# Moving the softmax division into the attention stage, scattering expert results by adding DMAs, and routing with one-hot products

## The chip, the cores and the metric

The kernel runs on one core of a Trainium2 chip. The metric is the device time of one execution, in microseconds; lower is better. Engines are named as in the profile: PE (TensorE), DVE (VectorE), ACT (ScalarE), POOL (GpSimd) and SP (SyncE, which only issues DMAs here).

## The reference

Two layers around one token stream `x` of 2 x 2048 tokens with 256 channels, all in fp32. Cut to what matters:

```python
x = x + _layernorm(rwkv_layer(_layernorm(x)))            # 1. RWKV time mix and channel mix
# 2. attention + mixture of experts
h = layernorm(x_in); q, k, v = h @ Wq, h @ Wk, h @ Wv    # 16 heads of 16 channels
attn = softmax(q k^T / 4)                                # 2048 x 2048 for each head and batch
x = x_in + (attn @ v) @ Wo
m = layernorm(x); probs = softmax(m @ Wg)                # 8 experts
wts, idx = top_k(probs, 2); wts = wts / wts.sum()
h1 = gelu(m @ W1[e] + b1[e]); ye = h1 @ W2[e] + b2[e]    # 256 -> 1024 -> 256 for each expert
out = x + sum_k wts[k] * ye[idx[k]]
# out is layer-normalised and added to what layer 2 was given
```

## The kernel before

Five stages follow each other, each a block of instructions for all engines; a block ends when every engine has ended.

1. `rwkv_phase` (to 601 us of the profiled execution) computes layer 1 and stores its result `X1`, the normalised `h1`, the values with a column of ones (`v_aug`) and q and k split into bf16 parts.
2. `attention_phase` works through 8 units (a batch and 4 heads) of 4 windows (512 queries each), 32 windows in all. A window has 16 steps over 128 keys. In each step PE computes 4 x 4 score products, adds four value products of the step before, and computes two "jobs" of the row maxima of the next window; ACT takes the exponential, DVE the maxima. Near the end of a window (step 13) the negated maxima are turned, copied by ACT (L1037) and put into rows of `q_stack` by four DMAs of SP (`neg_max`, L924); the next window's first scores (L988) wait for them. SP's queue is in order: at the head of a unit it issues all 24 loads of the next unit's `k_stack` and `q_stack`, then the `neg_max` of the unit's windows. At the stage's start SP also issues the loads of W1 and the biases (`beside.start`), then `neg_max(0)`, then a store of zeros over the 9 MB of expert slots (`beside.clear_slots`, L1783). ACT copies the sums of a window to `ctx_sums` (L1031) and POOL stores them undivided.
3. `route_phase` (8 chunks of 512 tokens): loads the row sums, takes their reciprocal, stores it and loads it again spread over rows; for each chunk loads contexts and reciprocals, scales (L1338), multiplies by Wo with half of the 128 rows zero (`project`, 16 products of 256 columns), adds (L1343), takes statistics, normalises (L1356), transposes, multiplies by Wg and takes the logits. Then softmax, `max` and `max_index` for the 32 groups of 128 tokens, counts for each expert, a prefix sum by two products (L1310), and from these the slot of each token's two choices and the expert of each of the 71 tiles of 128 slots (`eid`).
4. `scatter_phase`: 64 indirect DMAs of POOL (L1654) write the normalised tokens into slots; SP loads W2 meanwhile. Then `expert_phase`: for each tile j, SP loads 128 rows, PE transposes them (`turn_x`), `up` is 16 products, ACT takes gelu, `down` is 8 products; PE's order is up(j), turn_x(j+1), down(j-1). DVE copies the expert's W1 (L1617) and adds the bias (L1623); POOL stores y to its slots (L1525).
5. `combine_phase`: 8 steps, in each of which POOL gathers 8 blocks of 128 rows by indirect DMA (L1711), DVE forms the weighted sum, the statistics, the normalisation and the last sum.

An fp32 product counts as two instructions in the profile.

## Time and profile before

| | us |
|---|---|
| median of 3 runs (2878.78 to 2882.06) | 2880.56 |
| the profiled execution's own time | 2882.49 |
| its span, first to last instruction | 2880.8 |
| mean granted TensorE clock, of full speed | 0.92 |
| PE busy | 2427.5 (84%) |
| DVE busy | 1890.3 (66%) |
| ACT busy | 1703.4 (59%) |
| POOL busy | 433.1 (15%) |

Times in the rows below count from the span's first instruction. A group's "idle before" is the time in which its engine stood still ahead of it, with what ended the idle time. PEclk is the clock that TensorE was granted, in parts of full speed; 0.50 is 1.2 GHz and 1.00 is 2.4 GHz.

### The profile page before, as it was taken

How to read it: one execution, taken by the hardware profiler on the slowest of the kernel's cores; microseconds unless marked ns; L12 is line 12 of the kernel's file. 1: busy time of each engine (PE TensorE's matmuls, PEld its weight loads, DVE VectorE, ACT ScalarE, POOL GpSimd, SP SyncE). 2: the span in 40 equal slices, each digit the busy share in tenths (PEclk: the TensorE clock that was granted, in tenths of full speed). 3: DMA queues.
4: the chain of work that ended last, by engine and by line, in shares of the span. 5: the costliest groups of instructions: out<-in, count | busy, mean ns of one | idle time of the engine just before them, and what ended most of it. 6: DMA issues, size and time to landing. Idle time of an engine off the chain costs nothing. (4 is left out here: it accounts for less than half of the span.)

```text
span 2880.8 us, 52910 instructions
## 1 busy us (share of the span) xinstructions
PE 2427.5 (84%) x20034; PEld 1267.4 (44%) x20035; DVE 1890.3 (66%) x2468; ACT 1703.4 (59%) x3356; POOL 433.1 (15%) x520
## 2 busy tenths in 40 slices
PE   4699999738999999999999999995740899999930
PEld 2456666412222222222222222222640799999930
DVE  6688886348999999998999999970450222222226
ACT  4477775315888888888888888884110333333310
POOL 2122232130000000000000000000017111111146
PEclk8899999858999999999999999998865899999975
DMA  2022232287040120404031030003735111111136
GB/s 88 8 74 74 66 96 72 66 231 181 6 67 9 34 39 16 60 9 64 9 53 23 16 56 13 20 6 92 207 92 206 35 36 36 36 36 36 35 108 196
DMA packets 151643, 188.04 MB, mean 65 GB/s; under 512 B 14400, under 2 KB 121920, under 8 KB 151328
## 3 DMA queue, kind: packets, MB, share of 16 engines
q1 hardware_dynamic: 138768, 149.40, 20.4%
q0 software_dynamic: 12112, 34.49, 3.5%
q10 hardware_dynamic: 576, 1.57, 0.4%
q8 instruction: 128, 2.10, 0.3%
q14 instruction: 59, 0.48, 0.1%
HBM read 111.61 MB, written 73.40 MB: 64 GB/s over the span
## 5 line engine op out<-in xcount | busy, mean ns | idle before, releaser
L1066 DVE TENSOR_REDUCE part_max<-ps_scores 128x2 f32<-128x1024 f32 x1024 | 1205.5, 1221 | 137.0 <-PE ps_scores L971 109.4
L1050 ACT ACTIVATE probs<-ps_scores_t 128x512 f32<-128x512 f32 x2048 | 1106.5, 596 | 196.5 <-PE ps_scores_t L988 136.1
L988 PE MATMUL ps_scores_t<-q_stack,k_stack 99*32 99x512 bf16 (+1 forms) x8192 | 638.5, 384 | 15.6 <-DMA q_stack<-neg_max_rows 7.6
L1001 PE MATMUL ps_ctx<-probs,v_tiles 128*32 128x512 f32 x4096 | 535.5, 597 | 8.3 <-ACT probs L1050 7.1
L971 PE MATMUL ps_scores<-k_stack,q_stack 64*128 64x512 bf16 x2048 | 379.8, 396 | 53.1 <-DMA q_stack<-scr_parts 32.2
L988 PEld LDWEIGHTS ps_scores_t<-q_stack,k_stack 99*32 99x32 bf16 (+1 forms) x8192 | 189.0, 96 | 474.2 <-ACT probs L1050 288.7
L1582 ACT ACTIVATE xn<-e_xt,expert_vec 128x128 f32<-128x128 f32 x142 | 57.2, 453 | 418.1 <-PE e_xt L1534 418.1
L1544 PEld LDWEIGHTS e_up<-xn 128*128 128x128 f32 x2272 | 266.7, 193 | 6.1 <-DVE xn L1617 1.4
L1544 PE MATMUL e_up<-xn 128*128 128x128 f32 x2272 | 267.2, 277 | 2.0 <-ACT xn L1582 1.0
L971 PEld LDWEIGHTS ps_scores<-k_stack,q_stack 64*128 64x128 bf16 x2048 | 95.4, 93 | 381.3 <-issue 214.8
L1556 PE MATMUL e_down<-expert_w,xn 128*128 x1136 | 256.8, 380 | 0.0
L1623 DVE TENSOR_TENSOR xn<-e_down,expert_b 128x256 f32<-128x256 f32 x71 | 30.2, 425 | 337.2 <-PE e_down L1556 337.2
L1556 PEld LDWEIGHTS e_down<-expert_w,xn 128*128 128x128 f32 x1136 | 210.8, 191 | 25.3
L1001 PEld LDWEIGHTS ps_ctx<-probs,v_tiles 128*32 128x32 f32 x4096 | 97.5, 108 | 144.3 <-ACT probs L1050 97.9
L1593 ACT ACTIVATE xn<-e_up,xn 128x128 f32<-128x128 f32 x568 | 154.1, 394 | 2.9 <-PE e_up L1544 2.9
L1105 POOL TENSOR_TENSOR neg_max_parts<-neg_max,neg_max_parts 128x16 bf16<-128x16 f32 x32 | 6.7, 208 | 957.9 <-DVE neg_max L1072 957.9
L1525 POOL DMA_DIRECT2D scr_y_slots<-xn x71 | 83.8, 1180 | 438.6 <-DVE xn L1623 438.6
L677 PE MATMUL ps<-mixed,ffn_wk 128*128 128x512 f32 x256 | 116.5, 615 | 11.2 <-DVE mixed L281 11.2
L671 PE MATMUL ps<-ffn_wv,hidden 128*128 128x256 f32 x512 | 113.4, 383 | 4.8 <-ACT hidden L637 4.8
L1534 PE MATMUL e_xt<-xn 128*128 128x128 f32 x142 | 27.4, 275 | 100.2 <-DMA xn<-scr_x_slots 100.2
L1274 PE MATMUL r_ps<-r_wo,r_ctx 128*128 128x256 f32 x256 | 71.4, 449 | 46.1 <-DVE r_ctx L1338 46.1
L1616 DVE COPY xn<-expert_b 128x8 f32 x71 | 12.2, 172 | 147.6 <-issue 136.0
(201 smaller groups left out, 2150.5 us busy)
## 6 DMA issues: line engine op xcount, KB each, us to landing
expert_w<-in_W SPq DMA_DIRECT2D x16, 1024.0 KB, 14.0
scr_parts<-qk_parts SPq DMA_DIRECT2D x16, 768.0 KB, 6.6
k_stack<-scr_parts SPq DMA_DIRECT2D x90, 128.0 KB, 10.6
q_stack<-scr_parts SPq DMA_DIRECT2D x90, 128.0 KB, 10.8
scr_x_slots<-expert_zero_row SPq DMA_DIRECT2D x1, 9088.0 KB, 27.6
xn<-scr_x_slots SPq DMA_DIRECT2D x71, 128.0 KB, 2.0
scr_y_slots<-xn POOLq DMA_DIRECT2D x71, 128.0 KB, 2.9
scr_v_aug<-v_aug SPq DMA_DIRECT2D x16, 512.0 KB, 3.6
```

Of the source, the lines that this page charges most:

```text
L671: ins = pe.matmul(tok(bank)[:, q, :], lhs(k, q), rhs[:, k, :], start=(k == 0), stop=(k == n - 1))
L677: ins = pe.matmul(ps[:, bank, :], wt[:, d, o * P:(o + 1) * P], rhs(d), start=(d == 0), stop=(d == CH - 1))
L971: ins = pe.matmul(psM[:, n % 2, i, :], qst[lead(h), par, h, QW * qc + P * a:QW * qc + P * a + P], kst[lead(h), par, h, QW * c:QW * c + QW] ...
L988: ins = pe.matmul(psS[c:c + COLS, n % 3, :], kst[all_rows(h), par, h, kt * P + c:kt * P + c + COLS], qst[all_rows(h), par, h, QW * qc:QW * ...
L1001: ins = pe.matmul(psC[32 * h:32 * h + 32, :], vt[:, kt, 32 * h:32 * h + 32], pb[kt % 2][:, h, :], start=(kt == 0), stop=(kt == KT - 1))
L1050: act.activation(pb[kt % 2][:, h, :], psS[:, ring(w, kt, h) % 3, :], ACT.Exp, scale=DH ** -0.5).then_inc(S("ring_read"), 1)
L1066: v.tensor_reduce(pmx[:, 2 * p:2 * p + 2, a, c], psM[:, n % 2], AX.X, ALU.max).then_inc(S("max_read"), 1)
L1274: ins = pe.matmul(tok[b][:, q, :], cx[b][:, g, q * P:(q + 1) * P], wo[:, g, :], start=(g == 0), stop=(g == GROUPS - 1))
L1525: pool.dma_start(yout[j], y[:]).then_inc(S("y_stored"), 16)
L1544: ins = pe.matmul(psU[par][:, f, :], own[par][:, d, f * P:(f + 1) * P], xT[:, d, :], start=(d == 0), stop=(d == CH - 1))
L1556: ins = pe.matmul(psD[par][:, 0:C], hT[par][:, f, :], w2[:, f, e, :], start=(f == 0), stop=(f == FT - 1))
L1593: ins = act.activation(hT[par][:, f, :], psU[par][:, f, :], ACT.Gelu_apprx_tanh, bias=bias[par][:, f:f + 1])
```

## The change

- Contexts. A new class `Contexts` divides each window's sums inside the attention stage: `store` (SP) spreads the four rows of sums over 128 partitions, POOL takes the power -1, SP stores the 2048 inverses and loads them spread over rows, POOL multiplies (`divide`), SP stores the four 16-row blocks densely. It runs for window w during window w+1; the last one runs in `route_phase`.
- SP's order in a unit. The next unit's 24 stack loads are issued in three eights, one in each of the unit's first three windows, behind that window's `store`. The slots are no longer cleared. W2 is loaded in the attention stage: experts 4 to 7 ahead of `neg_max(0)`, experts 0 to 3 in the last unit into the room of `k_stack`/`q_stack` of even units.
- Route. Contexts need no scaling and no zero rows: `project` is 8 products a chunk instead of 16. The normalised tokens go to DRAM (`xn`). `max` and `max_index` run inside the chunk loop, on the logits; the softmax of 8 is replaced by the exponential of the difference of the two best. In place of slots for a scatter, the kernel computes for each slot its token and weight: in 8 pieces DVE builds one-hot matrices (128 x 8 x 71 and 128 x 8 x 128), ACT scales one by the weights, PE sums 8 products of 142 columns for each piece. `keep_busy` puts 4 unread products of 512 columns ahead of the prefix product and 14 behind it.
- `scatter_phase` is gone. In `expert_phase` POOL gathers tile j+3 from `xn` (`fetch`), and adds tile j's weighted result into `x_mid` by an indirect DMA with an add (`spread`), each issued only when the one before has landed. SP loads the outer residual (4 MB) once. PE runs 6 unread products ahead of the first tile. DVE has two small instructions more in a tile.
- `combine_phase` becomes `last_norm`: no gathers; statistics on DVE, power on POOL, scale and shift on ACT, last sum on DVE.

```diff
+THIRDS = (((0, LEAD),), ((0, REST), (1, LEAD[:2])), ((1, LEAD[2:]), (1, REST)))
+class Contexts:
...
+    def store(self, sp, w):
+        sp.wait_ge(self.copied, w + 1)
+        for h in range(4):
+            sp.dma_start(self.inv[32 * h:32 * h + 32, :], self.csb[32 * h + DH:32 * h + DH + 1, :]).then_inc(
+                self.sums_spread, 16)
+        sp.wait_ge(self.inverse, w + 1)
+        sp.dma_start(self.scr["inv"].rearrange("h (p t) -> (h p) t", p=32), self.inv[:]).then_inc(self.inv_stored, 16)
+        sp.wait_ge(self.inv_stored, 16 * w + 16)
+        for h in range(4):
+            sp.dma_start(self.inv_rows[32 * h:32 * h + DH, :], self.scr["inv"][h].partition_broadcast(DH)).then_inc(
+                self.inv_loaded, 16)
+        sp.wait_ge(self.divided, w + 1)
+        for h in range(4):
+            sp.dma_start(self.scr["ctx"][w, DH * h:DH * h + DH, :], self.csb[32 * h:32 * h + DH, :]).then_inc(
+                self.stored, 16)
+    def divide(self, pool, w):
+        pool.wait_ge(self.sums_spread, 64 * w + 64)
+        pool.tensor_tensor(self.inv[:], self.inv[:], self.mone[:], ALU.pow).then_inc(self.inverse, 1)
+        pool.wait_ge(self.inv_loaded, 64 * w + 64)
+        pool.tensor_tensor(self.csb[:], self.csb[:], self.inv_rows[:], ALU.mult).then_inc(self.divided, 1)
 # attention, SP
                     for qc in range(3):
+                        if 4 * u + qc > 0:
+                            out.store(sp, 4 * u + qc - 1)
+                        if nxt:
+                            for odd, parts in THIRDS[qc]:
+                                load_qk(sp, *nxt, (u + 1) % 2, odd, parts, "qk_loaded")
+                        elif qc == 0:
+                            beside.load_w2(sp, range(4))
                         neg_max(4 * u + qc + 1)
+                    out.store(sp, 4 * u + 2)
-                beside.clear_slots(sp)
 # route, PE, behind the chunk loop
+                def keep_busy(n):
+                    for _ in range(n):
+                        pe.matmul(ps[:, 3, :], ones[:], mT[:, 0, :], start=True, stop=True)
+                keep_busy(4)
                 pe.wait_ge(S("count"), 1)
...
+                keep_busy(14)
+                for r in range(PIECES):
+                    pe.wait_ge(S("weighted"), r + 1)
+                    for i in range(PIECE):
+                        ins = pe.matmul(slots, at_place[r % DEEP][:, i, :], at_tile[r % DEEP][:, i, :],
+                                        start=(r == 0 and i == 0), stop=(r == PIECES - 1 and i == PIECE - 1))
+                    ins.then_inc(S("slots"), 1)
 # experts, POOL
+                def fetch(j):
+                    wait(pool, S("x_turned"), j)
+                    pool.indirect_dma_start(xs[:], None, scr["xn"], bass.IndirectOffsetOnAxis(
+                        ap=token[:, j:j + 1], axis=0)).then_inc(S("x_slots"), 16)
+                def spread(j):
+                    pool.wait_ge(S("y"), j + 1)
+                    pool.indirect_dma_start(scr["x_mid"], bass.IndirectOffsetOnAxis(ap=target[:, j:j + 1], axis=0),
+                                            y[j % 2][:], None, compute_op=ALU.add).then_inc(S("y_added"), 16)
...
+                for j in range(NT):
+                    if j + 3 < NT:
+                        fetch(j + 3)
+                    if j > 0:
+                        pool.wait_ge(S("y_added"), 16 * j)
+                        pool.nop().then_inc(S("y_free"), 1)
+                    spread(j)
 # experts, PE, ahead of the first tile
+                for _ in range(6):
+                    pe.matmul(psU[1].rearrange("p f t -> p (f t)")[:, 0:512], w1[:, 0, 0, 0:P], w1[:, 0, 0, 0:512],
+                              start=True, stop=True)
 # experts, DVE
                 def out(j, par):
+                    v.tensor_copy(part[par][:], at(share, j))
                     v.wait_ge(S("down"), j + 1)
+                    v.tensor_tensor(y0[par][:], psD[par][:, 0:C], b2[:, e, :], ALU.add)
+                    v.drain()
+                    v.wait_ge(S("y_free"), j + 1)
+                    v.tensor_scalar(y[par][:], y0[par][:], part[par][:], None, ALU.mult).then_inc(S("y"), 1)
```

## Rows read from the trace of the kernel before

**Rows 1.** By stretch: length, busy PE, PEld, DVE, ACT, POOL; PEclk, DMA share, GB/s.

```profile
601.00:1984.00 1383.00, 1319.87 (x14368) 382.84 (x14368) 1212.54 (x1056) 1127.45 (x2113) 66.58 (x169) 0.97 0.22 46
650.00:660.00 10.00, 5.23 (x19) 1.05 (x19) 9.87 (x11) 1.54 (x2) 0.85 (x4) 0.50 0.00 1
1984.00:2154.00 170.00, 97.79 (x452) 83.95 (x452) 77.86 (x268) 20.51 (x26) 10.66 (x16) 0.74 0.57 155
...
2244.00:2773.00 529.00, 517.25 (x3550) 487.48 (x3550) 125.62 (x212) 205.25 (x711) 83.79 (x71) 0.99 0.11 35
```

**Rows 2.** DMA issues of the page, and the timeline around window 1's start.

```profile
scr_x_slots<-expert_zero_row SPq DMA_DIRECT2D x1, 9088.0 KB, 27.6
...
711.02 1.04 PE L988 MATMUL ps_scores_t<-q_stack,k_stack 99*32 99x512 bf16 x8 [7.20 <-DMA q_stack<-neg_max_rows]
```

**Rows 3.** Timeline: the end of attention and the route's chunk loop.

```profile
1983.58 0.58 ACT L1031 COPY ctx_sums<-ps_ctx 128x512 f32<-128x512 f32 x1 [1.24 <-PE ps_ctx L1001]
...
2009.95 16.38 PE L1274 MATMUL r_ps<-r_wo,r_ctx 128*128 128x256 f32 x64 [26.49 <-DVE r_ctx L1338]
...
2071.43 1.85 PE L1290 MATMUL r_ps<-r_wg,r_mT 128*128 128x8 f32 x16
...
2092.10 8.86 PE L1274 MATMUL r_ps<-r_wo,r_ctx 128*128 128x256 f32 x32 [2.32 <-DVE r_ctx L1338]
...
2130.07 0.19 DVE L1362 COPY r_logits<-r_ps 128x32 f32<-128x32 f32 x1 [7.08 <-PE r_ps L1290]
```

**Rows 4.** Timeline: DVE's first and last instruction in one chunk.

```profile
2091.96 1.22 DVE L1343 TENSOR_TENSOR r_x_mid<-r_ps,r_x_mid 128x1024 f32<-128x1024 f32 x1
...
2096.50 1.38 DVE L1356 TENSOR_SCALAR r_n_tile<-r_x_mid,r_mean_var,r_rstd 128x256 f32<-128x256 f32 x4 [1.12 <-POOL r_rstd L1262]
```

**Rows 5.** Groups of POOL's instructions, by form: the power.

```profile
L205 POOL TENSOR_TENSOR rstd<-rstd,minus_half 128x8 f32<-128x8 f32 x16 | 26.9, 1681 | 88.5 <-DVE rstd L266 88.5
```

**Rows 6.** Timeline: the tail of the route and W2's first load.

```profile
2142.24 1.22 PE L1310 MATMUL r_ps<-r_count,r_below 128*128 128x256 f32 x2 [12.20 <-DVE r_count L1415]
...
2151.81 0.67 DVE L1449 TENSOR_TENSOR r_inv_sums<-r_iota,r_tiles_cum 128x497 f32<-128x497 f32 x1
...
2153.76 0.39 SPq L1647 DMA_DIRECT2D expert_w<-in_W  x1
```

**Rows 7.** RWKV stage: 16 products of 512 columns, 4 normalisations on ACT.

```profile
331.23 13.90 PE L677 MATMUL ps<-mixed,ffn_wk 128*128 128x512 f32 x32
...
357.23 2.07 ACT L495 ACTIVATE h_tile<-X_tile,minus_mean,rstd 128x256 f32<-128x256 f32 x4
```

**Rows 8.** Timeline: the first expert tile.

```profile
2244.47 0.66 PE L1534 MATMUL e_xt<-xn 128*128 128x128 f32 x2 [100.16 <-DMA xn<-scr_x_slots]
```

**Rows 9.** Timeline: one period of the experts, and what follows a down.

```profile
2267.64 3.73 PE L1544 MATMUL e_up<-xn 128*128 128x128 f32 x32
...
2274.89 3.73 PE L1544 MATMUL e_up<-xn 128*128 128x128 f32 x32
2275.26 0.42 DVE L1623 TENSOR_TENSOR xn<-e_down,expert_b 128x256 f32<-128x256 f32 x1 [4.87 <-PE e_down L1556]
...
2276.34 1.41 POOL L1525 DMA_DIRECT2D scr_y_slots<-xn  x1 [5.83 <-DVE xn L1623]
```

**Rows 10.** DMA issues, median us to landing: all scatters, all gathers, first scatter.

```profile
scr_x_slots<-xn,slot POOLq DMA_INDIRECT x64, 2.4
c_y<-scr_y_slots,slot POOLq DMA_INDIRECT x64, 3.7
...
scr_x_slots<-xn,slot POOLq DMA_INDIRECT x1, 7.4
```

**Rows 11.** Timeline: end of the experts, start and end of the last stage.

```profile
2764.99 0.54 POOL L1525 DMA_DIRECT2D scr_y_slots<-xn  x1 [2.91 <-DVE xn L1623]
...
2773.27 0.39 SPq L1689 DMA_DIRECT2D c_x_mid<-scr_x_mid  x1
...
2875.46 1.23 DVE L1752 TENSOR_TENSOR c_x_outer<-c_x_outer,c_x_mid 128x1024 f32<-128x1024 f32 x1
```

More of the change, by code:

```diff
@@ L1195, in route_phase @@
-        hin = scr["h1"].rearrange("b (c q p) d -> b c p q d", q=NQ, p=P)
-        xout = scr["x_mid"].rearrange("b (c q p) d -> b c p q d", q=NQ, p=P)
-        NC = T // W
+        off = sb("first", [P, E_])
+        gap = sb("gap", [P, N])
+        wts = sb("weights", [P, 2, N])
+        sf = sb("slot_f", [P, 2, N])
+        place = sb("place", [P, 2, N])
+        start = sb("tile_start", [P, 2, N])
+        ROUND = 1.5 * 2 ** 23 * P
+        tot, cum, tmp = (sb(n, [P, N, E_]) for n in ("tot", "cum", "tmp"))
@@ new lines, in route_phase @@
+        tl = sb("tiles", [P, E_, N])
+        ee = sb("ends", [P, NT, E_ - 1])
+        ef, row, aside = (sb(n, [P, NT]) for n in ("expert_f", "token_f", "target_f"))
+        PIECE = 8
+        PIECES = 2 * N // PIECE
+        DEEP = 4
+        at_place = [t.rearrange("p k t -> p (k t)").rearrange("p (i t) -> p i t", t=P) for t in cx + n_tile]
+        at_tile = [sb(f"at_tile{b}", [P, PIECE, 2 * NT]) for b in range(2)]
+        at_tile += [xm_all[:, PIECE * 2 * NT * b:PIECE * 2 * NT * (b + 1)].rearrange("p (i t) -> p i t", i=PIECE)
+                    for b in range(2)]
@@ L1304, in _ @@
-                logits(B * NC - 2, 0)
-                turn(B * NC - 1, 1)
-                logits(B * NC - 1, 1)
+                pe.wait_ge(S("weights"), 16 * 2)
+                pe.wait_ge(S("ident"), 1)
+                project(0)
+                project(1)
+                turn(0)
+                for k in range(K):
+                    if k + 2 < K:
+                        project(k + 2)
+                    logits(k)
+                    if k + 1 < K:
+                        turn(k + 1)
@@ L1377, in _, with choose @@
-                add(NC - 1, 1)
-                normalise(NC - 1, 1)
-                take_logits(NC - 1, 0)
-                take_logits(NC - 1, 1)
+                def choose(k):
+                    at = slice(NQ * k, NQ * k + NQ)
+                    v.wait_ge(S("logits"), k + 1)
+                    v.tensor_copy(lg[:, at, :], psl[k % 2]).then_inc(S("choice"), 1)
+                    v.drain()
+                    for n in range(NQ * k, NQ * k + NQ):
+                        v.max(t8[:, n, :], lg[:, n, :])
+                    v.drain()
+                    for n in range(NQ * k, NQ * k + NQ):
+                        v.max_index(i8[:, n, :], t8[:, n, :], lg[:, n, :])
@@ L1389, in _ @@
                 v.drain()
-                v.tensor_reduce(c1[:], lg[:], AX.X, ALU.max)
+                v.tensor_copy(fi[:], i8[:])
+                v.tensor_tensor(gap[:], t8[:, :, 1], t8[:, :, 0], ALU.subtract).then_inc(S("gap"), 1)
                 v.drain()
-                v.tensor_tensor(lg[:], lg[:], wide(c1[:]), ALU.subtract).then_inc(S("shifted"), 1)
+                for k in range(2):
+                    v.tensor_tensor(m12[:, k], rows(iota[:, 0:E_]), wide(fi[:, :, k]), ALU.is_equal)
@@ L1393, in _ @@
+                v.drain()
+                v.tensor_tensor(cnt[:], m12[:, 0], m12[:, 1], ALU.add).then_inc(S("count"), 1)
                 v.wait_ge(S("exp"), 1)
-                v.tensor_reduce(c1[:], lg[:], AX.X, ALU.add)
+                v.tensor_scalar(c1[:], gap[:], 1.0, None, ALU.add)
                 v.drain()
@@ L1705, in _ @@
                 pool.memset(mhalf[:], -0.5)
+                pool.memset(mone[:], -1.0)
                 pool.drain()
[L1708 to L1713 removed]
@@ L1755 @@
+                for n in range(NS):
+                    stats(n)
+                    if n >= 2:
+                        residual(n - 2)
+                residual(NS - 2)
+                residual(NS - 1)
 class ExpertLoads:
```

642 lines of the change are left out of this document (318 added, 324 removed).

## The prediction

> **What bounds the kernel now.** I read the page first, then busy time by stretch, then the timeline of each stage that the change touches, then the landing times of the DMAs. The kernel is a row of stages with nothing beside them, so each stage is costed by what ends last in it. Attention and experts are PE's: 1319.87 of 1383 us and 517.25 of 529 us busy at clocks of 0.97 and 0.99 [rows 1]; nothing off PE shortens them, only their stalls count. In the route PE is busy for 97.79 of 170 us at a mean clock of 0.74. Between L1647 at 2153.76 and the first tile's transposes at 2244.47 [rows 6, 8] PE does nothing: 90.7 us of scatter. The last stage is 107.5 us from its first DMA at 2773.27 to the span's end at 2880.8, again without PE [rows 11]. So 369 us lie outside the PE-bound stages, and there the change works.
>
> **Attention.** Window 1 begins 7.20 us late: its max rows wait in SP's queue behind the zeros (27.6 us) and 24 stack loads [rows 2]. With no zeros and only 8 loads in window 0 that wait goes; some 2 us of half-clock products behind it go too: -9. The loads of four experts of W2 now stand ahead of neg_max(0). They are 4.2 MB; the zeros moved 9.3 MB in 27.6 us [rows 2], so 12 us at that rate. The DMA engines stood idle from 650 to 660 us [rows 1] and neg_max(0) falls near the end of that, so it costs 0 to 5; I take 1. The store chain of a window: four spreads (about 4 us with landing), the power on 16 values (POOL's power took 1681 ns on 8 values [rows 5]; I take 3), a store and a load through DRAM (2.4 and 4), a product of 512 values (1.5, an estimate below the power's price) and four stores (2): 17 us. With 8 loads (8 to 10 us) it ends before step 13, some 33 us into a window of 41 (711.02 to 1983.58 for 31 of them [rows 2, 3]), and POOL is free for the next maxima. It is hidden; without that cover each window would lose the excess, 10 us late in each of 31 windows being 310. Sum: -8.
>
> **Route to the last logits.** Before it takes 146.5 us, from L1031 at 1983.58 to the last copy of logits at 2130.07 [rows 3]. The reciprocal and its way through DRAM hold the first product until 2009.95. After, the first product needs only plain loads and Wg, the eleventh DMA that SP issues: about 8.5 us behind the end of attention, 1992.5. Two projects of 8 products (16 products took 8.86 at nearly full clock [rows 3], so 4.3 each, the first about 6), the first chunk's DVE chain and turn(0) end at 2005. Then SP is late: the last window's store chain holds its queue for 17 us, behind it come the loads of chunk 2, which land at about 2011.5. Project(2), logits(0) and turn(1) end at 2019.5. From there a chunk is PE's: project 4.3, logits 1.85 [rows 3], turn 1.07 and waits, 7.5 to 8 us. DVE needs 5.9 from L1343 to L1356 [rows 4], of which 1.1 is the wait for POOL, and 1.7 more for the max of 4 groups: 6.5. SP moves 2 MB a chunk, 260 GB/s. Five chunks at 7.8 reach 2058.5, then add(7), normalise, turn, mT and logits(7), partly at half clock, end at 2068.5: 85 us. Gain: -61.5.
>
> **Route's tail.** Before, 23.7 us to L1647. After: choice 1.7 and counts 1.7; the prefix product waits for 4 unread products. A 512-column fp32 product takes 0.87 us at full clock (13.90 for 16 [rows 7]), so 3.5 to 7 us, up to 3 of them uncovered; I take 1.5. Prefix 2.3 [rows 6]. DVE's chain to the tile starts is that of before, 8 us. Then 8 pieces. The nearest row is 0.67 us for 497 elements [rows 6], so 568 elements cost 0.75, twice, and 1024 cost 1.22 [rows 4]: 2.8 a piece, 22.4 in all. ACT's eight narrow copies (2.0) and PE's 8 products (2.1 at full clock) run one and two pieces behind: 4.1 after DVE. Fourteen unread products take 12.2 at full clock, and the first piece reaches PE 12.8 after the prefix, so they cost nothing warm. Last casts 1.5. Sum 1.7 + 1.7 + 1.5 + 2.3 + 8 + 22.4 + 4.1 + 1.5 = 43.2: +19.5.
>
> **To the first tile.** Before 90.7. After: block change (0.3 to 5, the two extremes among the stage changes of the trace; 1.5 taken), then the first gather. It starts beside the 4 MB load of the residual; the first scatter beside W2's load landed after 7.4 us, the median scatter after 2.4 [rows 10]. I take 8 from the start of the block to the first transposes; the 6 unread products (5.2 warm) lie inside. 9.5: -81.
>
> **Experts.** PE's period is 7.25 us, two ups apart [rows 9], and none of its instructions changes. DVE's two additions (0.2 and 0.3) have 4 us of slack. POOL goes from one issue to two. Say down(j) ends at 0. y(j) is there at 1.0, spread(j) is issued from 1.2 (to 3 where DVE's W1 copy is in its way: L1525 takes 1.41 us beside it and 0.54 without [rows 9, 11]), turn_x(j+3) ends at 4.1, fetch(j+4) is issued by 5.5 and has until 11. A gather landed 3.7 after its issue [rows 10]. spread(j+1) wants spread(j) landed by 8.3. No row shows an adding scatter. Its bounds: 2.4, the plain scatter, and 6.1, scatter plus gather, since it reads and writes; the worst plain landing is 7.4 [rows 10]. I take 4.5, nearer the first since the two halves of its 128 rows overlap. Up to about 6 it is hidden; beyond that every tile pays, 71 times. So 0, and -2 for a first tile at full clock.
>
> POOL's issue beside DVE's copy takes 0.9 us longer [rows 9, 11]. The Trainium skill (SBUF — State Buffer, section "SBUF: two separate sides") says that VectorE in a two-port mode and GpSimd take their shared port pair as an exclusive lock; by that rule, with which the two durations agree, POOL's two issues of a tile can lose at most one such copy, 1.2 us, and the sum stays. The same skill (DMA: Bandwidth & Descriptors, "Rules for kernel authors") says that an accumulating DMA reads its destination and writes it later; by that rule the value is nearer 6 than 2.4, and the sum would still hold, with no slack left.
>
> **Last stage.** From the last y (2764.8) to its first DMA before: 8.5 us. After: spread(69) must land before spread(70) is issued, two landings of 4.5 after y(69), which is 3.5 before the last y, then the same change of about 5: 11.5, +3. Then before 107.5 us. After: first load 4, DVE 8 statistics of 2.15 and 5 sums of 1.23 [rows 11] until the last statistics at 27.4, then POOL 2.1, ACT 2.07 [rows 7], the last sum 1.2: 32.8, and 4.1 from the last sum to the span's end as before [rows 11]: 37. -70.5.
>
> **Sum.** -8 - 61.5 + 19.5 - 81 - 2 + 3 - 70.5 = -200.5: span 2680.3. The execution's own time was 1.7 above its span, the median of the runs 1.9 below that execution, so the median forecast is 2680.
>
> **Rivals.** (A) The adding scatter sets the experts' pace. If its landing plus issue is p > 7.25, the cost is 71(p - 7.25): 53 us at 8.0, so 2733; 117 at 8.9 (landing 7.4), so 2797. For: one queue carries gather and scatter, and nothing in the trace bounds it. Against: 128 KB in 7 us is little, and 64 scatters went out in less than the 90.7 us, beside 8 MB of W2. (B) The unread products do not raise the clock in time. PE then needs 4.2 us a piece instead of 2.1, above DVE's 2.8, and the 14 unread products take 24.3: 24.3 + 33.6 against 34 in the plan, +24; with 4 at the prefix and 2 at the first tile, 2710. For: after an idle PE one prefix product of 256 columns took 1.22 us [rows 6] where 16 took 8.86 [rows 3]. Against: 12 us of products without a gap stand ahead of the pieces, and the experts, as dense, are at 0.99 [rows 1]. (C) Slower: mechanism A with a spread that lands 9.1 us or more after its issue, p above 10.1; then 71 x 2.85 = 202 eats the whole gain, and at p = 10.5 the time is 2911. Only the worst landing of 7.4, beside full DMA engines, comes near. (D) The store chain overruns its window: 31 windows at some 2 us, 2742.
>
> **How the numbers follow.** Forecast as summed 0.65 (its own range 2655 to 2708), B 0.11, A short of C 0.16, C 0.03, D 0.05. The bounds of the unknown terms are -4 to +4 for the prefix and start, -6 to +12 for the chunk loop, -5 to +5 for block changes, 0 to +5 for W2's loads: together about -25 and +28. The range takes in B, D in part and the near half of A: 2652 to 2740. Faster by over 0.2% (about what a measurement of this kernel tells from none) 0.96, within it 0.01, slower 0.03.
>
> **What would show it.** Window 1 starts without a wait on `neg_max_rows`; windows stay 41 us. First product of the route within 10 us of the last context copy; chunks 7.5 to 8 us apart; pieces 2.8 us apart on DVE with PEclk 1.00 in the last ones. First tile within 12 us of the last cast; ups 7.25 us apart; spreads landing in 3 to 6 us. Last stage 37 us. The prediction is wrong if ups are further apart than 7.25, if PE waits for `neg_max_rows` in many windows, or if DMA holds the chunk loop above 9 us.

## The result, and the profile after

The kernel after takes 2674.95 us (median of 4 runs, 2673.76 to 2676.32), the one before 2879.67 beside it (4 runs, 2878.21 to 2882.06): a ratio of 0.9291, 95% interval 0.9277 to 0.9305. The forecast was 2680 in a range of 2652 to 2740. The profiled execution's own time is 2674.19, its span 2672.5, 208.3 us shorter than before where the prediction summed 200.5.

The same stretches as in [rows 1], by the view of busy time (attention, the start of it, the experts):

```profile
600.00:1972.00 1372.00, 1315.08 (x14368) 381.53 (x14368) 1212.57 (x1057) 1127.45 (x2113) 180.43 (x206) 0.98 0.23 46
650.00:660.00 10.00, 5.08 (x19) 0.95 (x19) 9.87 (x11) 1.54 (x2) 0.85 (x4) 0.50 1.09 386
...
2106.00:2627.00 521.00, 517.81 (x3550) 487.56 (x3550) 152.94 (x350) 205.81 (x711) 205.07 (x141) 0.99 0.22 36
```

TensorE's work in attention and experts is what it was. From 650 to 660 us the DMA engines, idle before, are full of W2, and it cost 0.1 us at most: the first scores start at 662.7 before and 662.8 after. The last of these loads lands at 660.9, just ahead of them.

**Attention.** The chain's marks, the 32 copies of the window sums, by source line, and below it the one wait of PE for max rows that is left (columns: us in total, times, longest):

```profile
L1081 ACT COPY ctx_sums<-ps_ctx x32: 586/586/592, 705.3 to 1967.7; 128x512 f32<-128x512 f32 x32
...
PE ps_scores_t L1038 <- DMA q_stack<-neg_max_rows: 0.3, 1, 0.3
```

Before, these copies ran from 713.9 to 1983.6 [rows 3]. So 8.6 us were won ahead of the first copy, and 7.3 more over the 31 windows behind it. Nearly all of the 7.3 lies in windows in which a unit's 24 stack loads went out: before, 42.81 us passed from the 4th to the 5th copy and 44.18 from the 16th to the 17th, where a plain window takes 40.73; after, 41.11 and 40.73. The first copy itself lies between 705.3 and 707.3 us in the profiles of this kernel and of the nine that differ from it only behind its first window, so the 8.6 us are known to about 2.

**Route.** Timeline of the start, SP and PE:

```profile
1974.68 0.59 SPq L1272 DMA_DIRECT2D r_wg<-in_Wg  x1
...
1975.83 2.46 SPq L864 DMA_DIRECT2D ctx_inv<-ctx_sums  x4
...
1992.60 2.42 SPq L1262 DMA_DIRECT2D r_ctx<-scr_ctx  x4
```

```profile
1979.09 9.51 PE L1324 MATMUL r_ps<-r_wo,r_ctx 128*128 128x256 f32 x32 [11.46 <-DMA r_wg<-in_Wg]
1993.03 1.97 PE L1332 MATMUL r_ps<-r_ident,r_n_tile 128*128 128x128 f32 x8 [4.43 <-DVE r_n_tile L1427]
1998.26 6.70 PE L1324 MATMUL r_ps<-r_wo,r_ctx 128*128 128x256 f32 x16 [3.27 <-DMA r_ctx<-scr_ctx]
...
2013.48 3.62 PE L1324 MATMUL r_ps<-r_wo,r_ctx 128*128 128x256 f32 x16
...
2028.18 5.41 PE L1324 MATMUL r_ps<-r_wo,r_ctx 128*128 128x256 f32 x16 [1.39 <-DMA r_ctx<-scr_ctx]
...
2036.98 3.72 PE L1324 MATMUL r_ps<-r_wo,r_ctx 128*128 128x256 f32 x16 [0.78 <-DMA r_ctx<-scr_ctx]
```

```profile
2000.00:2040.00 40.00, 37.07 (x211) 32.92 (x211) 27.88 (x135) 7.24 (x10) 5.04 (x5) 0.90 0.91 276
```

SP is held by the last window's store chain from 1975.8 to 1991.5; only then does it load chunk 2, whose project waits 3.27 us and then runs at half clock (6.70 in place of 3.62). From chunk 3's project at 2007.41 to chunk 7's, 29.6 us for four chunks: 7.4 each. That mean hides two kinds of chunk. Where no project waits, PE needs 6.07 us (2007.41 to 2013.48). The projects of chunks 5, 6 and 7 wait 0.75, 1.39 and 0.78 us for their contexts, while the DMA engines are busy for 0.91 of the time, and these starts come 6.98, 7.72 and 8.80 us behind the one before; chunk 6's project, 5.41 us, also runs in part at half clock. The last logits are copied at 2055.02.

**Tail and first tile.** PE, then what ends the route and starts the experts:

```profile
2060.38 0.59 PE L1366 MATMUL r_ps<-r_count,r_below 128*128 128x256 f32 x2
...
2092.00 2.21 PE L1372 MATMUL r_ps<-r_x_mid,r_n_tile 128*128 128x142 f32 x16 [0.41 <-ACT r_x_mid L1392]
...
2095.57 0.20 DVE L1559 CAST target<-r_target_f 128x71 int32<-128x71 f32 x1
2096.03 0.35 SPq L1612 DMA_DIRECT2D x_outer<-scr_X  x1
...
2096.07 5.39 PE L1679 MATMUL e_up<-expert_w 128*128 128x512 f32 x12 [1.86 <-PEq L1256]
...
2096.82 1.76 POOL L1619 DMA_INDIRECT e_x_slots<-scr_xn,token  x1 [51.50 <-SPq L1609]
...
2106.68 0.69 PE L1652 MATMUL e_xt<-e_ident,e_x_slots 128*128 128x128 f32 x2 [5.23 <-POOLq L1632]
...
2108.36 6.28 PE L1662 MATMUL e_up<-e_xT,e_own 128*128 128x128 f32 x32 [0.99 <-ACT e_xT L1704]
```

The count is there at 2058.25, the prefix starts at 2060.38 behind the unread products. A piece of 16 instructions takes PE 2.21, which is full clock, and waits 0.41 for its operands: DVE sets 2.62 a piece. The prefix's and pieces' lines answer to L1310 in [rows 6]. Then 5.2 us pass between the end of the six unread products and the first transposes (the first gather lands at 2106.05, 9.23 us behind its issue), and the first ups run at half clock, 6.28 for what takes 3.73 later.

**Experts.** Two ups, one tile of the steady state, and the landings (us from issue: min, median, max) of spread and fetch:

```profile
2130.41 3.73 PE L1662 MATMUL e_up<-e_xT,e_own 128*128 128x128 f32 x32
...
2131.86 1.86 POOL L1624 DMA_INDIRECT scr_x_mid<-e_y,target  x1 [3.47 <-DVE e_y L1748]
...
2137.66 3.73 PE L1662 MATMUL e_up<-e_xT,e_own 128*128 128x128 f32 x32
```

```profile
DMA to landing us min/median/max: 3.6/4.1/4.5
...
DMA to landing us min/median/max: 2.6/2.7/9.2
```

The period is 7.25 us as in [rows 9]. GpSimd waits 3.47 us for each y, so it is not what sets the pace. The 9.2 is the first gather, issued at 2096.82.

**End.** The last y, the last spread, the last stage's first load, one of its powers beside DVE's sum, its last sum (as [rows 11]):

```profile
2627.12 0.35 DVE L1748 TENSOR_SCALAR e_y<-e_y_whole,e_share 128x256 f32<-128x256 f32 x1
2628.91 1.55 POOL L1624 DMA_INDIRECT scr_x_mid<-e_y,target  x1 [3.06 <-DMA scr_x_mid<-e_y,target]
2637.16 3.84 SPq L1796 DMA_DIRECT2D expert_w<-scr_x_mid  x8
...
2659.73 1.91 POOL L1809 TENSOR_TENSOR c_rstd<-c_rstd,c_minus_half 128x4 f32<-128x4 f32 x1 [0.55 <-DVE c_rstd L1834]
...
2668.23 1.23 DVE L1840 TENSOR_TENSOR x_outer<-x_outer,expert_w 128x1024 f32<-128x1024 f32 x1 [2.54 <-ACT expert_w L1820]
```

### The profile page after: what moved, and what is told of

It reads as the page before. It is cut to its first block and busy times, and to the rows that moved or that the text cites. A ratio compares the mean times of both kernels' runs of the same rounds, so it can differ in the third digit from the quotient of the medians.

```text
span 2672.5 us, 52447 instructions
## 1 busy us (share of the span) xinstructions
PE 2425.8 (91%) x20082; PEld 1261.4 (47%) x20083; DVE 1880.7 (70%) x2535; ACT 1728.4 (65%) x3444; POOL 557.7 (21%) x514
## 5 line engine op out<-in xcount | busy, mean ns | idle before, releaser
L1038 PE MATMUL ps_scores_t<-q_stack,k_stack 99*32 99x512 bf16 (+1 forms) x4096 | 317.5, 383 | 5.5 <-ACT probs L1100 5.0
L1038 PE MATMUL ps_scores_t<-expert_w 99*32 99x512 bf16 (+1 forms) x4096 | 317.9, 384 | 0.0
L1662 PEld LDWEIGHTS e_up<-e_xT,e_own 128*128 128x128 f32 x2272 | 267.2, 193 | 6.1 <-issue 2.6
L1662 PE MATMUL e_up<-e_xT,e_own 128*128 128x128 f32 x2272 | 267.7, 277 | 2.0 <-ACT e_xT L1704 2.0
L1674 PE MATMUL e_down<-expert_w,e_hT 128*128 x1136 | 256.8, 379 | 0.0
L1021 PE MATMUL ps_scores<-expert_w 64*128 64x512 bf16 x1024 | 194.9, 404 | 52.0 <-DMA expert_w<-scr_parts 32.5
L1674 PEld LDWEIGHTS e_down<-expert_w,e_hT 128*128 128x128 f32 x1136 | 210.4, 190 | 25.7
L1624 POOL DMA_INDIRECT scr_x_mid<-e_y,target x71 | 136.5, 1922 | 249.9 <-DVE e_y L1748 246.8
L1021 PE MATMUL ps_scores<-k_stack,q_stack 64*128 64x512 bf16 x1024 | 185.0, 386 | 0.0
L1715 ACT ACTIVATE e_hT<-e_up,e_bias 128x128 f32<-128x128 f32 x568 | 154.6, 394 | 2.9 <-PE e_up L1662 2.9
## 6 DMA issues: line engine op xcount, KB each, us to landing
expert_w<-in_W SPq DMA_DIRECT2D x16, 1024.0 KB, 12.3
```

The source lines that it names most:

```text
L1021: ins = pe.matmul(psM[:, n % 2, i, :], qst[par][lead(h), h, QW * qc + P * a:QW * qc + P * a + P], kst[par][lead(h), h, QW * c:QW * c + QW] ...
L1038: ins = pe.matmul(psS[c:c + COLS, n % 3, :], kst[par][all_rows(h), h, kt * P + c:kt * P + c + COLS], qst[par][all_rows(h), h, QW * qc:QW * ...
L1624: pool.indirect_dma_start(scr["x_mid"], bass.IndirectOffsetOnAxis(ap=target[:, j:j + 1], axis=0), y[j % 2][:], None, compute_op=ALU.add).t ...
L1662: ins = pe.matmul(psU[par][:, f, :], own[par][:, d, f * P:(f + 1) * P], xT[:, d, :], start=(d == 0), stop=(d == CH - 1))
L1674: ins = pe.matmul(psD[par][:, 0:C], hT[par][:, f, :], w2[:, e, f, :], start=(f == 0), stop=(f == FT - 1))
L1715: ins = act.activation(hT[par][:, f, :], psU[par][:, f, :], ACT.Gelu_apprx_tanh, bias=bias[par][:, f:f + 1])
```

## The experiments

Twelve kernels ran. Each is the kernel after with the edit shown, except the first two of the attention part, which edit the kernel before. Medians are compared with 2674.95 us, which ranged over 2.6 us in its own four runs, so a difference below some 1.5 us is read from the trace and not from the run times. The traces differ too where nothing was edited: from the last copy of sums to the last logits 86.1 to 88.2 us, and the tail 40.7 to 41.6. Of the kernel before, measured beside each group, the medians were 2879.65 to 2880.17, and 2878.58 beside the last four.

### Attention: which part of SP's new order gave what

**The thirds alone**, in the kernel before (zeros left where they were):

```diff
-                    for odd in range(2):
-                        load_qk(sp, *nxt, (u + 1) % 2, odd, LEAD + REST, "qk_loaded")
                 for qc in range(3):
+                    if nxt:
+                        for odd, parts in THIRDS[qc]:
+                            load_qk(sp, *nxt, (u + 1) % 2, odd, parts, "qk_loaded")
```

> The kernel before with one thing of the change: a unit's 24 stack loads go out as 8, 8 and 8 over its first three windows; the zeros stay. In the kernel before, the window at each unit's boundary took 0.3 to 3.4 us more than 40.73 (6.9 us in all more than in the kernel after). Theory (the burst of loads stalls TensorE): these 6.9 us go; window 1 still waits behind the zeros, less the 16 loads that no longer stand there, some 4 us: about -7 to -13, 2867 to 2873 us. Rival (the stalls come from another part of the change, as GpSimd's loop): boundaries stay, -0 to -4.

Measured: 2865.06 us (2863.1 to 2867.15) against 2878.58, ratio 0.9951 (0.9933 to 0.997). The last copy of window sums (the first comes at 706.22):

```profile
1968.37 0.58 ACT L1033 COPY ctx_sums<-ps_ctx 128x512 f32<-128x512 f32 x1 [1.24 <-PE ps_ctx L1003]
```

The time fell by 13.5 us, more than the theory's 13, which had left window 1 some 4 us late. By the trace this one edit brings nearly the whole gain of the stage, 15.2 of 15.9 us: with 8 loads behind the zeros instead of 24 the max rows of window 1 are in time, zeros or no zeros, and every window at a unit's head takes 40.72 or 40.73 us. The view of DMAs from 650 to 720 us, 40 slices of 1.75 us, first of the kernel before, then of this one, shows where the rows had stood:

```profile
DMA  0000003999999999999999999999999997000004
GB/s 0 0 0 0 2 4 119 386 386 382 379 387 387 387 387 387 386 378 385 389 347 148 117 126 129 141 143 133 136 133 131 131 133 95 8 0 0 5 0 155
```

```profile
DMA  0000000799999999999999999300001999920300
```

Before, the DMA engines are full from 661 to 709 us, first with the zeros at 386 GB/s and then with the stack loads at 130. ACT's copy of the rows ends at 699.0 and SP issues them at 699.03, at once; the scores that wait for them start only at 711.02 [rows 2], 9 us behind the last of the four issues, when the DMA engines have fallen idle. The rows were not held back at SP, but behind transfers already handed to the DMA engines. Here the engines are free from about 695 on. Both went out from SP; whether rows issued by another engine would pass the loads was not tried.

**The zeros late**, in the kernel before:

```diff
-                beside.clear_slots(sp)
...
                         neg_max(4 * u + qc + 1)
+                        if 4 * u + qc == 1:
+                            beside.clear_slots(sp)
```

> The kernel before with the zeros written behind the max rows of window 2 in place of ahead of window 1. Theory: the 7.2 us wait of window 1 goes with the half-clock products behind it, as the prediction said: -8.6, 2871 us, boundaries as before. Rival (the 24 loads alone keep window 1 late, or the zeros take their time wherever they stand): less than -4.

Measured: 2871.16 us (2867.63 to 2872.96, 10 runs), ratio 0.9972 (0.9962 to 0.9981), -7.4. The first copy comes at 706.82 in place of 713.90, the windows at boundaries stay at 42.6, 42.8, 41.5 and 41.7 us. So the wait of window 1 needs both the zeros and the burst of 24 loads; taking away either ends it. The boundary stalls are the burst's alone. PE's waits in this kernel, from 660 to 1980 us, show a part of them as time in which it waited for nothing that the profile shows:

```profile
PE ps_scores_t L989 <- issue: 2.9, 3, 1.7
PE ps_scores L972 <- issue: 1.3, 1, 1.3
```

and the DMA engines of the kernel before in 1325 to 1370 us, around the longest of them (1.76 us at 1357.74), and of the kernel after in 1314 to 1356, the same window:

```profile
DMA  0003989999999899999999999930000000000000
```

```profile
DMA  0001600000003000239999999200000000000000
```

The 24 loads keep all DMA engines full for some 25 us, the 8 loads for 9. The likely cause is that PE's own instructions are loaded through the same engines. The packets of the trace's instruction queue q8 bear this out: 16 KB each, 109 of them between 700 and 1975 us, or one every 11.7 us; they are taken here to be PE's, the engine with by far the most instructions in this stage. Ahead of the stall that ends at 1357.74 such a packet started 16.8 us behind the one before it and landed at 1356.25; PE went on 1.5 us later, in the middle of a row of eight products. In the six such stalls of over 0.8 us in three traces with whole bursts, PE goes on 1.4 to 1.8 us behind such a landing each time; with the thirds there is no such stall. No run varied the instruction loads alone, so this is read from the traces and not shown by an experiment.

**The thirds undone**, in the kernel after:

```diff
-THIRDS = (((0, LEAD),), ((0, REST), (1, LEAD[:2])), ((1, LEAD[2:]), (1, REST)))
+THIRDS = (((0, LEAD + REST), (1, LEAD + REST)), (), ())
```

> The 24 stack loads of the next unit issued at once at the head of a unit, as in the kernel before, all else as after. In the kernel before, the window at a unit's boundary took 41.2 to 44.2 us in place of 40.73 (6.9 us over the eight units), in the one after 40.7 to 41.1. Theory: it is the burst of loads that stalls TensorE there: +5 to +7, 2681 us, while window 1 still starts without a wait on the max rows, since the zeros are gone. Rival 1: the stalls came from something else that changed (the loop on GpSimd, now unrolled): 0. Rival 2: the 24 loads alone already make window 1 late: +7 at the first window more, 2688 us.

Measured: 2719.64 us (2715.86 to 2720.88), +44.7, where the expectation had +14 at most. The first copy of sums is 0.94 us later, within its spread, but six other windows take 46.2 to 48.4 us:

```profile
PE ps_scores_t L1038 <- DMA q_stack<-neg_max_rows: 15.4, 3, 5.6
PE ps_scores_t L1038 <- DMA expert_w<-neg_max_rows: 13.4, 3, 5.2
```

```profile
842.56 1.70 SPq L874 DMA_DIRECT2D scr_ctx<-ctx_sums  x4
862.86 3.08 SPq L972 DMA_DIRECT2D q_stack<-neg_max_rows  x4
...
873.04 1.04 PE L1038 MATMUL ps_scores_t<-q_stack,k_stack 99*32 99x512 bf16 x8 [5.39 <-DMA q_stack<-neg_max_rows]
```

```profile
DMA  0024000004100269999999999999999990000000
```

The last line is the DMA engines from 826 to 880 us. SP is not late: ACT's copy of the rows ends at 862.83 and the rows are issued at 862.86. But the store chain stands ahead of the 24 loads and ends at 844.3, so the burst, which began at the head of a unit in the kernel before and was over in time, now fills the DMA engines until some 872 us, and the rows land behind it. The late windows took 47.3 us on average, 6.5 more than 40.73, of which 4.8 are the wait; the rest was not taken apart. The prediction's rival D was a chain that overruns in SP's queue; the danger lay one place further on, and the thirds are what let the store chain into the attention stage.

### The unread products

```diff
-                keep_busy(4)                  # (1), (3)
...
-                keep_busy(14)                 # (1), (2)
...
-                for _ in range(6): pe.matmul(psU[1] ...)      # (1)
```

(1) none at all; (2) only the fourteen gone; (3) only the four gone.

> All unread products taken out: the 4 ahead of the prefix, the 14 ahead of the pieces, the 6 ahead of the first tile. Theory (they hold TensorE's clock): the prefix no longer waits for the four, -2.2 us, but TensorE is then idle for some 13 us ahead of the pieces and does the first of them at half clock, 4.4 us each in place of 2.2 against VectorE's 2.6, so the tail ends 4 to 14 us later; the six lie inside the first gather and give 0. Sum about +5, median near 2680 us. Rival (the clock rises by itself or the pieces hide it): -2, 2673 us, with the last pieces still at 2.2 us. Rival B of the prediction in full, half clock in all 8 pieces: +14, 2689 us.

> Only the 14 unread products between the prefix and the pieces taken out. Theory: first pieces at half clock, as in the run without any, without the gain at the prefix: +7, median near 2682 us. Rival (not needed): 0, 2675 us. The PEclk of the stretch and the duration of the pieces' first products tell.

> Only the 4 unread products ahead of the prefix taken out. In the kernel after, the count is there at 2058.25 and the prefix starts at 2060.38, behind the last of them. Theory: TensorE's idle time there would be only 3 us, the clock does not fall in it, the wait of 2.2 us goes: -2, 2673 us. Rival: the clock falls, the two prefix products take 1.2 us each in place of 0.6, and some of the fourteen run at half clock behind them: -1 to 0.

Measured: (1) 2674.2 (2673.93 to 2675.22), (2) 2675.39 (2675.06 to 2679.27), (3) 2671.97 (2671.14 to 2677.66). From the last copy of logits to the last cast: 40.75 us after, (1) 39.7, (2) 40.9, (3) 39.7. The pieces without any unread product:

```profile
2075.06 5.93 PE L1370 MATMUL r_ps<-r_at_tile,r_ctx 128*128 128x142 f32 x32 [12.30 <-ACT r_at_tile L1390]
2080.82 4.24 PE L1370 MATMUL r_ps<-r_x_mid,r_n_tile 128*128 128x142 f32 x32
2085.48 2.21 PE L1370 MATMUL r_ps<-r_at_tile,r_ctx 128*128 128x142 f32 x16 [0.42 <-ACT r_at_tile L1390]
```

```profile
2075.00:2081.00 6.00, 5.94 (x34) 5.94 (x35) 5.85 (x8) 4.39 (x18) 0.00 (x0) 0.69 0.00 1
2081.00:2096.00 15.00, 12.90 (x96) 11.70 (x95) 11.76 (x18) 10.07 (x40) 0.00 (x0) 1.00 0.00 0
```

The clock is down without them (0.50 in the idle stretch ahead of the pieces, 0.69 over the first two), and the theory's first half is right. But the first two pieces take 2.97 us each, the clock rises in them, and from the third on PE works at 2.1 a piece against VectorE's 2.62 and has caught up by the fifth. The last piece ends where it would have. So the fourteen give 0, not 7; I had priced the slow pieces and not the catching up. The four cost 1 us: with them the prefix runs at full clock but 2.1 us later, without them it starts as soon as the count is there and takes 1.22 and 1.06 in place of 0.59 twice. So (3) went by its rival, the gain in the tail is 1.0 us. The theory had the clock high there; but the last logits already ran at half clock (3.58 us where others take 1.85), and it was the four that raised it. The other 2 of the 3.0 us between the medians lie in the chunk loop (86.1 us in place of 87.3) and the experts (519.7 in place of 520.4), where nothing was edited. The six give nothing either: the first tile's ups took 5.21 us without them, and 5.54 to 6.34 with them.

### The first gather

```diff
+                sp.wait_ge(S("x_turned"), 4)
                 sp.dma_start(x1[:], scr["X1"]...)
```

> The 4 MB load of the residual waits until four tiles are turned; nothing else changes. In the kernel after, the first gather lands 9.2 us after its issue, the others 2.7 at the median, and GpSimd is idle for 6.5 us between its memset and the identity's select. Theory (the gather stands behind the residual's load in the DMA engines, and GpSimd's drain waits for it): the gather lands at about 2.7, the first transposes come behind the 6 unread products, 5.2 us sooner, and the first tile's ups run at full clock, 3.8 in place of 6.3: -7.5, median near 2667.5 us. Rival (the first gather is slow by itself, as the first of its queue): landing stays at 8 to 9 us and the time at 2675.

Measured: 2670.55 (2669.81 to 2672.28), -4.4. The first gather lands 3.5 us after its issue in place of 9.2, and the first transposes and ups do what the theory said (5.5 us from the last cast to the first transposes in place of 10.9, ups in 3.81). Then the transfer, moved, meets another gather, that of tile 4, which lands after 9.9 us:

```profile
2129.67 0.44 PE L1653 MATMUL e_xt<-e_ident,e_x_slots 128*128 128x128 f32 x2 [3.16 <-DMA e_x_slots<-scr_xn,token]
2130.64 5.40 PE L1675 MATMUL e_down<-expert_w,e_hT 128*128 x16 [0.54 <-issue]
```

Ups at 2122.78 and 2135.89 are 13.1 us apart where the period is 7.25, so 5.9 are given back. The cause of the late first gather is shown, the rival (slow as the first of its queue) is out. The next edit loads it in smaller pieces (`X1rows` stands here for the rearranged `scr["X1"]`):

```diff
-                sp.dma_start(x1[:], X1rows).then_inc(pre.x1_loaded, 16)
+                for i in range(8):
+                    sp.wait_ge(S("x_turned"), 4 + 2 * i)
+                    sp.dma_start(x1[:, 4 * i:4 * i + 4, :], X1rows[:, 4 * i:4 * i + 4, :]
+                                 ).then_inc(pre.x1_loaded, 16)
...
-                        v.wait_ge(pre.x1_loaded, 16)
+                        v.wait_ge(pre.x1_loaded, 128)
```

> The kernel after with the residual's load in 8 pieces of 512 KB, one behind every second turned tile from the fourth on. With the whole load behind tile 4, the first transposes came 5 us sooner, but the gather of tile 4 was late by 3.2 us and one down product ran at half clock, 5.0 us lost in all. Theory: a piece takes the DMA engines 1.2 us, no gather is late: the whole 7.5 us come, 2667 us. Rival: each piece makes a gather or a spread late a little, up to 8 times 0.5: 2671 us.

Measured: 2665.81 (2665.15 to 2669.84), -9.1, 1.6 more than the theory's sum, which is no more than the runs spread. Eight gathers beside a piece land after 3.9 to 4.4 us where the others take 2.7, and PE waits for none in the whole stage: up to 4.4 us the delay is hidden.

### The last store chain on ScalarE's queue

```diff
-                contexts.store(sp, NWIN - 1)
...
             def _(act):
+                contexts.store(act, NWIN - 1)
```

> The store chain of the last window in the route goes from SyncE's queue to ScalarE's, which has nothing to do there until the first transposed chunk. In the kernel after, SyncE is held by it from 1975.8 to 1991.5 us and the project of chunk 2 waits 3.3 us for its context. Theory: chunk 2's loads are issued as soon as the first sum has read its buffer, the 3.3 us go, the rest of the loop follows 3.3 us sooner: -3.3, 2671.7 us. Rival (the DMA engines, busy for 0.66 of the stretch, set the pace of the chunks): the wait moves into chunks 3 to 7, where 0.8 to 1.4 us are waited already: 0 to -1.

Measured: 2667.88 (2666.01 to 2668.33), -7.1. From the last sum's copy to the last copy of logits 79.2 us in place of 87.3. Chunk 2:

```profile
1993.95 4.29 PE L1323 MATMUL r_ps<-r_wo,r_ctx 128*128 128x256 f32 x16
```

The wait of 3.27 is gone, and with it the idle time that had put project(2) at half clock (6.70 to 4.29), and 1.8 of the 4.43 ahead of the first transposes, since the last window's division is over on GpSimd before the first power has to start there. The 3.27 of the wait and the 2.4 of the clock go together: a stall that lets the clock fall is worth more than it shows. Chunks 4, 5 and 7 still wait 0.69, 1.49 and 0.96 us for their contexts: the rival's waits are there, but they did not grow by what was saved.

### The adding scatter

```diff
-                                            y[j % 2][:], None, compute_op=ALU.add).then_inc(S("y_added"), 16)
+                                            y[j % 2][:], None).then_inc(S("y_added"), 16)
```

> The scatter of each tile without the addition: the rows overwrite instead, so the sum over two experts and the residual is left out. It measures what the addition costs. In the kernel after, a spread keeps GpSimd for 1.86 us and lands 4.1 us after its issue. Theory: landing goes to about 2.4 us, GpSimd's issue to about 1.0, and the experts' period stays at 7.25 us, since both are hidden; only the last two spreads, which follow one another at the end, give some 3 us: about 2672 us. Rival (the addition holds TensorE somewhere): period below 7.25.

Measured: 2672.32 us (one run, so the trace is read and not the time). Landings and issues of GpSimd (duration ns, then landing us):

```profile
L1624 POOL DMA_INDIRECT scr_x_mid<-e_y,target x71: 969/1854/1869, 2126.7 to 2629.8; - x71
...
DMA to landing us min/median/max: 2.4/3.3/3.7
```

The period stays at 7.25. The addition costs 0.8 us of landing at the median, and 1.2 between the shortest ones. GpSimd's 1.86 us is not the addition's: without it the median is 1.85. Alone, at the end, an issue takes 0.97 without the addition and 1.55 with it. From the last y to the next stage it is 6.3 us, with the addition 10.0.

```diff
-            y[j % 2][:], None, compute_op=ALU.add).then_inc(S("y_added"), 16)
+            y[j % 2][:], None, compute_op=ALU.add).then_inc(S("y_once"), 16)
+        pool.wait_ge(S("y_once"), 16 * j + 16)
+        pool.indirect_dma_start(...the same...).then_inc(S("y_added"), 16)
```

> Each tile's spread is issued, waited for, and issued again, so that every expert output is added twice; that doubles the experts' part of the sum. It puts the chain of GpSimd beyond the period and tests the formula of rival A, 71(p - 7.25). Theory: p = two landings of 4.1 us and a fetch issue of 1.0, 9.2 to 9.4: +138 to +153, 2813 to 2828 us. Rival (the next tile's fetch and y overlap so that only part of it adds up, or the second spread lands faster): p under 8.3, less than +75.

Measured: 2781.16 us (one run), +106.2. The chain of GpSimd in the steady state:

```profile
2304.55 1.02 POOL L1619 DMA_INDIRECT e_x_slots<-scr_xn,token  x1 [0.30 <-issue]
2307.30 1.57 POOL L1624 DMA_INDIRECT scr_x_mid<-e_y,target  x1 [1.73 <-DMA scr_x_mid<-e_y,target]
2311.38 1.55 POOL L1627 DMA_INDIRECT scr_x_mid<-e_y,target  x1 [2.51 <-DMA scr_x_mid<-e_y,target]
```

The fetch is issued while the second spread is under way, so p is not two landings and a fetch (9.2) but 8.64 us, from the first and last spread (2126.3 to 2731.1, 70 apart). 70(8.64 - 7.25) is 97. Most of the other 9 lies at the end: there the last spreads of the kernel after follow each other faster than 7.25 us (3 in all), and one landing more stands behind the last pair (4.5). Rival A's formula holds, its condition did not come about. The single chain in the kernel after, by the same rows, is estimated at half, 4.3 us, against 7.25.

### Together

The edits (3), the pieces of the residual and the chain on ScalarE's queue in one kernel:

> The kernel after with three edits of single runs: no 4 products ahead of the prefix (-2.8), the last store chain on ScalarE's queue (-7.1), the residual's load in 8 pieces (-7.5). Theory: they lie in three stages that follow one another, so they add: -17, 2658 us. Rival: the chunk loop, sooner at its end by 7 us, and the tail share a clock, so that the prefix without the four runs longer at half clock: up to 3 us less.

Measured: 2658.24 us (2656.89 to 2661.6, 5 runs), ratio to before 0.9236 (0.9221 to 0.9251), whose interval lies below that of the kernel after. 16.7 us less than after, where the three alone gave 3.0, 7.1 and 9.1: they add up within the spread of the runs. By the trace each gain is there whole: 79.0 us to the last logits, 39.7 in the tail, 5.5 to the first transposes.

## Why the prediction was right, term by term

The time came out 5 us below the forecast, well inside the range. Most terms were sized by the right mechanism. Four steps missed all the same: the windows at the heads of the units, which have no term in the sum; the pace of the chunk loop, whose size was right by luck; the clock of the first tile; and the price of a fallen clock in the tail.

| term | predicted | measured |
|---|---|---|
| attention, to the last copy of sums | -8 | -15.9 |
| from there to the last logits | -61.5 (85 after) | -59.2 (87.3 after) |
| route's tail, to the last cast | +19.5 (43.2) | +17.1 (40.75) |
| to the first tile's transposes | -81 (9.5) | -79.8 (10.9) |
| experts, to the last y | -2 | +0.1 |
| last y to the last stage | +3 (11.5) | +1.5 (10.0) |
| last stage | -70.5 (37) | -72.2 (35.3) |
| sum | -200.5 | -208.4 |

**Attention** holds all of the net error; the other terms miss by up to 2.4 us each and cancel. The step was right about window 1 (-9 predicted, -8.6 measured) and about the hidden store chain (16.6 us from 869.2 to 885.8 for the 17 forecast, in a window of 41), and W2's loads cost 0.1, not 1. What it missed is a gain: the windows at the heads of units, five of which were 0.5 to 3.4 us too long already before. The view of waits named a part of it ("issue", 4.0 us in all) and so did the span of 31 windows, 1269.7 us against 31 times 40.73 = 1262.6; the prediction read neither. It named the zeros and the loads together as the cause of window 1's wait, which the two runs on the kernel before bear out: either alone is harmless. But it put the rows in SP's queue; they were issued on time and waited behind transfers under way. The prediction's bounds of the unknown terms also add up to -15 and +26, not to its -25 and +28, and none was for the windows.

**Route to the last logits** came out 2.3 long for two errors that nearly cancel. The first product came 11.3 us after the start of the last copy where 8.9 was forecast, and missed the sign "within 10 us": Wg, issued as the last of the eleven, landed 4.4 behind its issue. SP's held queue made chunk 2 late as forecast, 30.5 us behind the last copy where 27.9 was worked out, but project(2) then ran at half clock, which was not in the sum. The chunks behind it came 7.4 us apart and not 7.8, by luck: the prediction called them PE's at 7.5 to 8, but PE at full clock needs 6.07 (a project is 3.62 us, not 4.3), and the rest is waits for the context loads, with the half clock behind the longest of them. The step that failed is the claim that PE sets the pace from there on; in the last three chunks the loads do.

**Tail.** Pieces at 2.62 and not 2.8; the unread four cost 2.1 at the prefix where 1.5 was taken, 1.0 of it net. The claim that the fourteen "cost nothing warm" is right, and the runs add that they also bring nothing: rival B's price (+24) assumed half clock in all eight pieces and the fourteen still in place. With the unread products the clock did not fall in the pieces (2.21 us each); without them it fell and cost nothing.

**First tile.** 8 us for the first gather, taken from the scatter beside W2's load [rows 10], was 9.2; the block change took 0.3 for SP and 1.05 for GpSimd's gather, not 1.5. The cause given for a slow gather, the residual's load beside it, is shown by moving that load. The 2 us for a first tile at full clock failed (+0.1 in the experts' row in place of -2): the six unread products end 5.2 us before the transposes, and the ups run at 6.28. The prediction itself put the six inside the gather's 8 us and then counted on their clock.

**Experts.** The adding scatter was taken at 4.5 us between bounds of 2.4 and 6.1; it is 4.1, and adds 0.8 to the plain one in the same place. Rivals A and C wanted a chain beyond 7.25 us and 10.1; it is near 4.3. The Trainium skill (DMA: Bandwidth & Descriptors, "Rules for kernel authors") says that an accumulating DMA reads its destination and writes it later. The trace agrees in direction, 4.1 us against 3.3 without the addition; that the value would be nearer 6 than 2.4, as the prediction worked out from it, did not come about.

**Last y to the last stage.** The terms given, two landings of 4.5 less 3.5 and a change of about 5, add up to 10.5, not 11.5. Measured are 10.0: the last spread is issued 1.8 us behind the last y, lands 3.6 later, and 4.6 more pass to the first load.

**Last stage.** DVE's statistics are 1.40, 0.38 and 0.17 us, under 2.0 where 2.15 was taken, and 3.0 us follow the last sum where 4.1 did before.

## What to carry to other kernels

A small transfer with a deadline landed late here whenever a burst filled the DMA engines at its issue for longer than it had, even when it was issued at once: issuing 24 loads as three eights gave 13.5 us on the kernel before and was worth 45 on the one after, where a store chain pushes the burst towards the deadline. W2's burst, which ended in time, cost nothing. Multiply a steady loop's period by its count and compare with the stage's span before predicting; what is left over is a stall that a change of order may take away or double. And when a loop comes out at the forecast pace, look at its single periods: a mean of 7.4 us here held 6.07 and 8.80. Products run only to hold the clock pay if the slow products behind them set the end; where another engine sets the pace and PE can catch up, they are worth nothing, and ahead of a short dependent product they cost.

## What the runs showed of the hardware

- Indirect DMAs of GpSimd: 128 rows of 1 KB scattered with an addition land 4.1 us after their issue (3.6 to 4.5), without it 3.3 (2.4 to 3.7), gathered 2.7. The issue keeps GpSimd 1.55 us with the addition and 0.97 without when VectorE is quiet, and 1.86 or 1.85 beside VectorE's 1.23 us copy of W1.
- A gather beside a 4 MB load lands at 9.2 to 9.9 us; beside pieces of 512 KB (landing after 4.2 themselves) it lands at 3.9 to 4.4, and PE waited for none.
- While stack loads of 128 KB fill the DMA engines, all together move about 130 GB/s, with the engines as full as under the zeros at 386.
- The instruction queue q8 moves packets of 16 KB over the DMA engines, one every 11.7 us in attention. Under whole bursts of loads PE stood still for 0.8 to 1.8 us and went on 1.4 to 1.8 us behind such a packet's landing, six times of six; that it waited for these instructions is likely and not shown by a run.
- GpSimd's power: 1.01 to 1.05 us for 4 values a partition and 1.91 beside VectorE's two-operand sum.
- TensorE: after 12.3 us of idle time 32 instructions of 142 columns took 5.93 us, the next 32 took 4.24 and the granted clock was 1.00 from there on.
- A stage change cost 0.3 us where the engines were quiet. Behind a last scatter on GpSimd, 4.6 us pass from its landing to the next stage's first DMA with the addition, 3.2 without.
